# The first feed-forward block of a decoder: its weights quantised inside the cross-attention, its three passes in one stage, and maxima over partitions by transposes

## The edit

The three weight matrices are loaded at the start of the cross-attention into a buffer that now lives through the layer, and each step of a cross-attention tile ends with one of 24 pieces of their quantising (three matrices, two halves, four parts). The four-tile loop of the cross-attention is unrolled, and the copy of the second group of transposed weights stands ahead of the residual sum. The weight stage keeps the 36 transposes, copies them in nine wide copies on ScalarE and VectorE, and holds the reduction of x over partitions. The three passes are one stage without loops: the maxima of the gate are taken per block and chunk, those of the product per pair of chunks, the maxima over partitions go through two transposes on TensorE, the scales of up and product are formed together, and TensorE projects the first block of the third pass ahead of them. `SG`, `U`, `OQ` and tiles of other stages lie in the same buffer.

```diff
@@ -1011,7 +1011,16 @@
         def tile(n):
             return bass.ds(n, 1)
 
+        def every(step):
+
+            for n in range(NT):
+                step(n, n % 2)
+
         with nc.Block() as block:
+            @block.sync
+            def _(sp):
+                env.f0_weights.load(sp, A)
+
...
                     keep_turned(n, u, 0)
                     if before_end(n, 1):
                         maxima(n + 1, v, 0)
+                    keep_turned(n, u, 1)
                     if after_start(n, 1):
                         add(n - 1, v)
-                    keep_turned(n, u, 1)
                     if before_end(n, 1):
...
                     if before_end(n, 1):
                         normalise(n + 1, v, 2)
-
-                tiles(dve, step)
+                    weights.quantise(dve, n - 3)
+
+                every(step)
...
@@ -1381,15 +1395,22 @@
         sem = ctx.enter_context(semaphores(nc, name))
         sb = lambda n, s, d=F32: ctx.enter_context(nc.sbuf_tensor(name + n, s, d))
         most, allmost, inv = sb("most", [P, 1]), sb("allmost", [P, 1]), sb("inv", [P, 1])
-        reduced, spread, chain = sem("reduced"), sem("spread"), sem("chain")
+        row, wide = sb("row", [1, 1]), sb("wide", [1, P])
+        reduced, turned, widened, spread, chain = sem("reduced"), sem("turned"), sem("widened"), sem("spread"), sem("chain")
+        ROW, BACK = env.banks[0:1, 6, 0:P], env.banks[:, 7, 0:1]
         with nc.Block() as block:
             @block.vector
             def _(dve):
                 step = Steps(dve, chain)
-                dve.tensor_reduce(most[:], amax, AX.X, ALU.max).then_inc(reduced, 1)
+                dve.tensor_reduce(most[:], amax, AX.XY, ALU.max).then_inc(reduced, 1)
+                dve.wait_ge(turned, 1)
+                step.then(dve.tensor_reduce(row[:], ROW, AX.X, ALU.max))
+                dve.tensor_copy(wide[:], row[:].broadcast_to((1, P))).then_inc(widened, 1)
                 dve.wait_ge(spread, 1)
                 if unit is not None:
-                    step.then(dve.tensor_tensor(allmost[:], allmost[:], unit, ALU.mult))
+                    step.then(dve.tensor_tensor(allmost[:], BACK, unit, ALU.mult))
+                else:
+                    step.then(dve.tensor_copy(allmost[:], BACK))
                 step.then(dve.tensor_scalar(scale, allmost[:], 1.0 / QMAX, 1e-12, ALU.mult, ALU.max))
                 step.then(dve.reciprocal(inv[:], scale))
                 if unit is not None:
@@ -1397,69 +1418,116 @@
                 else:
                     step.then(dve.tensor_copy(factor, inv[:]))
 
+            @block.tensor
+            def _(pe):
+                pe.wait_ge(reduced, 1)
+                pe.transpose(ROW, most[:], env.ident[:]).then_inc(turned, 1)
+                pe.wait_ge(widened, 1)
+                pe.transpose(BACK, wide[:], env.ident[0:1, 0:1]).then_inc(spread, 1)
+
...
+class Ffn0Weights:
+
+
+
...
+        self.scale, self.inv = (ctx.enter_context(nc.sbuf_tensor("f_" + n, [P, 3 * self.nb], F32)) for n in ("scale", "inv"))
+        self.loaded = [sem(f"loaded{k}") for k in range(3)]
+        self.quantised = sem("quantised")
+        self.steps = 0
+
+    def load(self, sp, A):
...
+    def quantise(self, dve, n):
+
+        if not 0 <= n < 24:
+            return
+        k, half, part = n // 8, n % 8 // 4, n % 4
+        cols = slice(6 * D * k + 3 * D * half, 6 * D * k + 3 * D * half + 3 * D)
+        blocks = slice(self.nb * k + self.nb // 2 * half, self.nb * k + self.nb // 2 * half + self.nb // 2)
+        w, s, v = self.W[:, cols], self.scale[:, blocks], self.inv[:, blocks]
+        b = w.rearrange("p (n k) -> p n k", k=32)
+        wide = lambda a: a.unsqueeze(2).broadcast_to((P, self.nb // 2, 32))
+
+        def done(ins):
+            self.steps += 1
+            ins.then_inc(self.quantised, 1)
+
+        if part == 0:
+            dve.wait_ge(self.loaded[k], 16)
+            if half:
+                dve.wait_ge(self.quantised, self.steps)
+            dve.nop(nofuse=True)
+            done(dve.tensor_reduce(s, b, AX.X, ALU.max, apply_absolute_value=True))
+        elif part == 1:
+            dve.wait_ge(self.quantised, self.steps)
+            done(dve.tensor_scalar(s, s, 1.0 / 7.0, 1e-12, ALU.mult, ALU.max))
+            dve.wait_ge(self.quantised, self.steps)
+            done(dve.reciprocal(v, s))
+            dve.wait_ge(self.quantised, self.steps)
+            done(dve.tensor_tensor(b, b, wide(v), ALU.mult))
+        elif part == 2:
+            dve.wait_ge(self.quantised, self.steps)
+            done(dve.tensor_scalar(w, w, MAGIC, MAGIC, ALU.add, ALU.subtract))
+        else:
+            dve.wait_ge(self.quantised, self.steps)
+            done(dve.tensor_tensor(b, b, wide(s), ALU.mult))
+
...
+def stage_ffn0_weights(nc, env, unit_x, scale_x):
+
+
+    with ExitStack() as ctx:
...
+            "turned", "kept", "act_kept", "free_again", "reduced", "spread", "chain"))
+        most, allmost = sb("most", [P, 1]), sb("allmost", [P, 1])
+        W = env.room
+        Wg, Wu = (W[:, k * 6 * D:(k + 1) * 6 * D].rearrange("p (m c) -> p m c", c=D) for k in range(2))
+        Wd = W[:, 12 * D:18 * D].rearrange("p (m c) -> p m c", c=F0)
+        gu, down = env.wguT[:].rearrange("p c k n -> p (c k n)"), env.wdT[:].rearrange("p c n -> p (c n)")
+
+        turns = [(w, m, c) for c in range(CH) for w in (Wg, Wu) for m in range(M0)] + [(Wd, m, c) for c in range(M0) for m in range(CH)]
+        copies = [gu[:, 512 * n:512 * n + 512] for n in range(6)] + [down[:, 512 * n:512 * n + 512] for n in range(3)]
+        with nc.Block() as block:
+            @block.vector
+            def _(dve):
...
+                for n in range(1, 9, 2):
+                    dve.wait_ge(turned, n + 1)
+                    dve.tensor_copy(copies[n], env.banks[:, n % 8, :]).then_inc(kept, 1)
+                step = Steps(dve, chain)
+                dve.wait_ge(spread, 1)
+                step.then(dve.tensor_scalar(unit_x, allmost[:], 1.0 / QMAX, 1e-12, ALU.mult, ALU.max))
+                step.then(dve.reciprocal(scale_x, unit_x))
+                dve.wait_ge(kept, 4)
+
             @block.gpsimd
             def _(pool):
                 pool.wait_ge(reduced, 1)
                 pool.partition_all_reduce(allmost[:], most[:], P, RMAX).then_inc(spread, 1)
 
-
...
-
-        turns = [(w, m, c, env.wguT[:, c, k, m * P:(m + 1) * P]) for k, w in enumerate((Wg, Wu)) for c in range(CH) for m in range(M0)]
-        turns += [(Wd, m, c, env.wdT[:, c, m * P:(m + 1) * P]) for c in range(M0) for m in range(CH)]
-        with nc.Block() as block:
-            @block.sync
-            def _(sp):
-                sp.dma_start(Wg, A["L0_ffn_w_gate"].rearrange("(m p) c -> p m c", p=P)).then_inc(loaded[0], 16)
...
-                    step.then(dve.tensor_tensor(b, b, wide(v), ALU.mult))
-
-                    step.then(dve.tensor_scalar(w, w, MAGIC, MAGIC, ALU.add, ALU.subtract))
-                    step.then(dve.tensor_tensor(b, b, wide(s), ALU.mult))
-
             @block.scalar
             def _(act):
...
-                for n, (src, m, c, _) in enumerate(turns):
-                    if n % (len(turns) // 3) == 0:
-
-                        pe.wait_ge(quantised, 6 * (n // (len(turns) // 3) + 1))
-                    if n % 4 == 0 and n >= 32:
-                        pe.wait_ge(kept, n // 4 - 7)
+                for n, (src, m, c) in enumerate(turns):
+                    if n == 32:
+                        pe.wait_ge(free_again, 1)
                     mm = pe.transpose(env.banks[:, n // 4 % 8, (n % 4) * P:(n % 4 + 1) * P], src[:, m, c * P:(c + 1) * P], env.ident[:])
                     if n % 4 == 3:
...
-        stage_scale(nc, env, "f0x_", env.amax[:], None, s_x, f_x)
-
...
-        x_int, g_done, g_kept, g_maxed = sem("x_int"), sem("g_done"), sem("g_kept"), sem("g_maxed")
-        with nc.Block() as block:
+        stage_ffn0_weights(nc, env, s_x, f_x)
...
+        with ExitStack() as inner, nc.Block() as block:
+            buffer = env.room[:, 0:M0 * BLK]
+            SG = buffer.rearrange("p (u m n) -> p u m n", u=2, m=M0)
+            U = buffer.rearrange("p (m n) -> p m n", m=M0)
+
             @block.vector
             def _(dve):
+
                 dve.memset(magic[:], MAGIC)
                 step = Steps(dve, x_int)
                 for b in range(NBLK):
                     x = env.XT[:, :, BLK * b:BLK * (b + 1)]
                     step.then(dve.tensor_scalar(x, x, f_x, MAGIC, ALU.mult, ALU.add))
                     step.then(dve.tensor_scalar(x, x, MAGIC, None, ALU.subtract))
-                with dve.Fori(0, NBLK) as b:
-                    dve.wait_ge(g_kept, M0 * b + 2 * M0)
-                    dve.tensor_reduce(most_h[:, bass.ds(b, 1), 0], H[:, :, bass.ds(BLK * b, BLK)], AX.XY, ALU.max,
-                                      apply_absolute_value=True).then_inc(g_maxed, 1)
-
-            @block.scalar
-            def _(act):
```

(161 more changed lines are left out.)

169 lines of the change are left out of this document (47 added, 122 removed).

## The program it belongs to

```python
xn = _layernorm(x, ln_gamma, ln_beta)                      # cross-attention
...
attn = jax.nn.softmax(scores, axis=-1)
...
def act_qdq(x):                                            # feed-forward
    qmax = 2.0 ** (ACT_BITS - 1) - 1.0
    scale = jnp.maximum(jnp.max(jnp.abs(x)) / qmax, 1e-12)
    return jnp.clip(jnp.round(x / scale), -qmax - 1.0, qmax) * scale
def lpbq_dequant(w):
    O, I = w.shape
    qmax = 2.0 ** (W_BITS - 1) - 1.0
    wb = w.reshape(O, I // BLOCK, BLOCK)
    s = jnp.maximum(jnp.max(jnp.abs(wb), axis=-1, keepdims=True) / qmax, 1e-12)
    wq = jnp.clip(jnp.round(wb / s), -qmax - 1.0, qmax) * s
    return wq.reshape(O, I)
x = act_qdq(x)
up = act_qdq(x @ lpbq_dequant(w_up).T)
gate = act_qdq(x @ lpbq_dequant(w_gate).T)
sig = fixed_qdq_u16(jax.nn.sigmoid(gate))
gate = act_qdq(gate * sig)
o = act_qdq(gate * up)
return o @ lpbq_dequant(w_down).T
```

## The kernel as it stood

| what | us |
|---|---|
| median of 3 runs | 2369.62 |
| profiled execution, its time / span | 2369.14 / 2367.4 |
| TensorE, VectorE, ScalarE, GpSimd busy | 1863.1, 1633.8, 1122.2, 623.5 |
| cross-attention, start of a tile to the next: in the loop / in the unrolled tiles at the end | 10.84 / 10.67 |
| quantising one third of the weights (6 VectorE operations, 128x1536) | 1.75, 0.19, 0.45, 1.76, 0.96, 1.76 |
| last VectorE operation of the cross-attention ends | 1159.34 |
| first matmul of the gate pass starts | 1200.72 |
| last matmul of the gate pass ends / first of the up pass starts | 1285.45 / 1292.74 |
| granted TensorE clock, 1020 to 1100 / 1180 to 1250 / 1385 to 1450 | 1.00 / 0.82 / 0.86 |

### One profiled run, no edit

How to read it: one execution, slowest core, us unless ns; L and a number is a source line. 1 busy time by engine, 2 the same in 40 slices (tenths; PEclk the granted TensorE clock), 3 DMA queues, 4 the chain that set the end, 5 groups by cost and what they waited for, 6 DMA issues and landing times. The chain is left out here.

```text
span 2367.4 us, 30692 instructions
## 1 busy us (share of the span) xinstructions
PE 1863.1 (79%) x8954; PEld 1080.2 (46%) x8954; DVE 1633.8 (69%) x3875; ACT 1122.2 (47%) x3049; POOL 623.5 (26%) x957
## 2 busy tenths in 40 slices
PE   7699999999958499999578969796876010299998
PEld 4244444444326266666433424673442000166765
DVE  3677868777713377777643968665886688689996
ACT  1366667666743255656324857331114442245443
POOL 5023132231110011111000630242333000057775
PEclk9799999999989799999889989998998555599999
DMA  8426154071012300000100000003001200100000
GB/s 185 67 41 96 28 86 77 14 121 30 2 66 68 114 1 0 0 0 0 40 0 0 0 0 0 1 0 100 1 1 28 45 0 1 33 10 14 16 17 18
DMA packets 56997, 78.37 MB, mean 33 GB/s; under 512 B 21294, under 2 KB 46245, under 8 KB 53157
## 3 DMA queue, kind: packets, MB, share of 16 engines
q1 hardware_dynamic: 54553, 76.43, 15.1%
q10 hardware_dynamic: 2316, 0.40, 0.1%
HBM read 49.31 MB, written 27.10 MB: 32 GB/s over the span
## 5 line engine op out<-in xcount | busy, mean ns | idle before, releaser
L540 DVE TENSOR_REDUCE nm<-banks 128x1 f32<-128x512 f32 (+3 forms) x608 | 368.8, 655 | 145.1 <-PE banks L734 119.6
L480 ACT ACTIVATE PT<-banks 128x512 f32<-128x512 f32 (+3 forms) x768 | 345.3, 493 | 206.4 <-PE banks L747 190.3
L747 PE MATMUL banks<-Qs,Ks 99*128 99x512 bf16 (+3 forms) x768 | 249.5, 331 | 25.3 <-DMA Qs<-nmT 14.9
L730 PE MATMUL banks<-Ks,Qs 96*128 96x512 bf16 (+3 forms) x768 | 236.7, 339 | 18.8 <-DVE nm L540 10.1
L1166 ACT ACTIVATE Pr<-banks,nmx 128x77 f32<-128x77 f32 x512 | 158.7, 328 | 90.4 <-DVE nmx L1040 87.3
L412 POOL TENSOR_SCALAR_AFFINE_SELECT PT<-PT 128x512 f32<-128x512 f32 x128 | 81.2, 635 | 392.1 <-ACT PT L480 392.1
L1494 PE MATMUL banks<-XT,wguT 128*128 x384 | 169.5, 604 | 18.4 <-DVE XT L1508 11.1
L762 PE MATMUL banks<-PT,V 128*32 128x512 f32 (+3 forms) x1536 | 163.7, 498 | 0.0
L2459 PE MATMUL banks<-wguT,h_xqT 128*128 128x352 f32 x512 | 160.9, 468 | 0.1
L747 PEld LDWEIGHTS banks<-Qs,Ks 99*128 99x128 bf16 x768 | 73.6, 98 | 187.4 <-ACT PT L480 122.4
L1215 PE MATMUL banks<-G,xnT 128*128 (+2 forms) x384 | 151.9, 520 | 0.9 <-ACT xnT L1175 0.9
(11 more groups left out here) (358 smaller groups left out, 3937.3 us busy)
## 6 DMA issues: line engine op xcount, KB each, us to landing
parts_d<-part SPq DMA_DIRECT2D x96, 128.0 KB, 2.4
Qs<-parts_d SPq DMA_DIRECT2D x96, 128.0 KB, 5.2
Ks<-parts_d SPq DMA_DIRECT2D x16, 384.0 KB, 9.8
vw_d<-vws SPq DMA_DIRECT2D x32, 154.0 KB
VW<-vw_d SPq DMA_DIRECT2D x4, 1152.0 KB
X<-in_x_dram SPq DMA_DIRECT2D x4, 1024.0 KB, 10.5
Ks<-parts_d SPq DMA_DIRECT2D x16, 256.0 KB, 6.3
out_dram<-vt_xo SPq DMA_DIRECT2D x32, 128.0 KB, 1.7
```

The source lines that it names most:

```text
L480: act.activation(PT[:, K % 3, h, 0:n], scores_at(G, k, h)[:, 0:n], ACT.Exp, scale=HD0 ** -0.5).then_inc(exp_done, 1)
L540: dve.tensor_reduce(out, a, AX.X, ALU.max, negate=True).then_inc(s_maxed, 1)
L730: mm = pe.matmul(o[:, a * stride:a * stride + k1 - k0], Qs[0:ROWS, G % NG, h, t * P:(t + 1) * P], Ks[0:ROWS, G % NG, h, k0:k1], start=True ...
L747: mm = pe.matmul(o[:, 0:q1 - q0], Ks[0:ROWSM, G % NG, h, j * P:(j + 1) * P], Qs[0:ROWSM, G % NG, h, q0:q1], start=True, stop=True)
```

## A guess before measuring

Stages with barriers between them put gaps on the path; TensorE nearly fills the cross-attention. Weights minus 28, passes minus 4, product's maxima into third pass minus 14, unrolling minus 4, warmth minus 2: minus 52, giving 2318 us, range 2304 to 2334.

## Measured

The edit saved 2.3% of the run time.

The kernel with the change takes 2315.76 us (median of 4 runs, 2308.38 to 2318.99) against 2369.11 us in the same comparison: a ratio of 0.9771, 95% interval 0.9746 to 0.9797, so 53.35 us less. The profiled execution is the fastest of the four (2308.38 us), 7.4 us under the median. It is 60.7 us shorter than the profiled one of before; 57.5 us of that lie in the stages that the change touches.

The account below looks back on a forecast made before the run.

Parts of the forecast that it names:

- The quantising fits VectorE's holes.: Cross-attention tiles: quantising in 24 parts of an estimated 0.5 to 1.45 us fits VectorE's 1.54 us idle time per tile.
- Minus 28 for the weights, 11 us staying.: Last cross-attention maximum to first scaling of XT: 39.7 us falls by 28; 36 transposes, reduction and two barriers stay, about 11.
- Minus 4 between gate and up.: Gate and up passes: TensorE's 7.29 us gap shrinks to about 4 and the table load leaves the path, minus 4 us.
- Minus 14 from the product's maxima into the third pass.: Last product maximum to first rounding: 15.3 us becomes about 7; TensorE's early block keeps some 6 more; minus 14 us.
- The last maxima and the longer final scale cancel.: End of the third pass and final scale: the last maxima and the longer final scale about cancel.
- Moving the copy ahead of the sum is worth nothing; unrolling 0.17 us a tile, 4 us.: Cross-attention: copy order only moves TensorE's wait, worth nothing; unrolling 24 tiles saves 0.17 us each, minus 4 us.
- A warmer TensorE, minus 2.: TensorE's clock: resting less, TensorE may start warmer, minus 2 us.
- The strongest way to a slower kernel: Cross-attention: added parts and unrolled code stretch 32 tiles by 2 us each, costing 64 us, time 2382 us; slower 0.02.

## Afterwards

### Why the prediction was right, and which terms were off

The change took 53.35 us off 2369.11 us (ratio 0.9771). The main cause is the weights: from the last maximum of the cross-attention to the first scaling of the feed-forward input passed 39.66 us before and 10.07 us after. Of these 29.6 us, 20.9 are the quantising: with it alone put back behind the cross-attention the stretch took 30.98 us and the kernel 2334.07 us. The other 8.7 us no run took apart. The rows show two things: VectorE's idle time ahead of this work fell from 6.17 us (barrier and load) to 1.52 us (barrier alone), so by these rows the early load is worth 4.65 and not the 6.17 that the prediction put down to it; and GpSimd's reduction, for which VectorE waited 6.01 us behind the transposes, now runs beside them.

- *"The quantising fits VectorE's holes."* Right. TensorE sets the pace of a cross-attention tile, and VectorE waited about 1.5 us for it before the first copy of each tile. The largest of the 24 parts takes 1.50 us, and the copy behind it starts at once. Tiles with and without a part take 10.61 or 10.62 us, and a kernel with no quantising at all still took 354.10 us for the cross-attention against 353.96 with it. Work of 24.6 us, as it measured when put behind the cross-attention, vanished into idle time of an engine that is not the bottleneck there.
- *"Minus 28 for the weights, 11 us staying."* Measured minus 29.6, 10.07 staying. What stays is two chains side by side: 36 transposes of 6.68 us with their copies, and GpSimd's reduction, which starts at 1153.87, 5.6 us after VectorE's maximum, and ends at 1154.25. The Trainium skill's page "GPSIMD Engine Reference", section "Instruction dispatch", says that the first call of a kernel freshly loaded onto GpSimd pays a load of about 6 us; the traces agree: 5.7 to 6.1 us from the entry MODIFY_POOL_CONFIG to the reduction, and 0.5 us of waiting where no such entry stands.
- *"Minus 4 between gate and up."* Too small: gate and up together shrank by 6.33 us. TensorE's gap fell from 7.29 to 2.77 us, where about 4 was forecast. By VectorE's rows 2.5 us lie ahead of the gate's last maximum, whose last operation takes 0.69 us where one over the whole block took 3.35; 0.3 us lie between it and the first rounding of the gate; and 3.6 us from there to the last product maximum. In that last part the table load (1.28 us) no longer stands ahead of the first sigmoid, as forecast, and TensorE's granted clock in the first 19 us was 1.00 instead of 0.88. No run takes these apart.
- *"Minus 14 from the product's maxima into the third pass."* Measured minus 9.47 to the first rounding and minus 4.89 behind it, 14.4 together. The runs show the shares: with GpSimd's reduction in place of the two transposes the stretch grew by 3.5 us, so by difference the rest of the 9.5, about 6, belongs to the three small stages and their barriers that are gone. With TensorE's first block moved behind the transposes the third pass ended 4.5 us later, where some 6 were forecast for it. That block only just fits into TensorE's rest of 10.14 us: in the kernels with the sum put first again and with the loop put back, where the up pass began at a granted clock of 0.84 and 0.92, it ended 1.2 us too late and the stretch to the first rounding took 7.0 us instead of 5.82.
- *"The last maxima and the longer final scale cancel."* Nothing was saved at the maxima: the last block's three smaller reductions take 3.46 us in a row where one took 3.35. The final scale grew by 0.48 us, since there GpSimd's reduction had only cost a wait of 0.48 us and the two transposes cost more.
- *"Moving the copy ahead of the sum is worth nothing; unrolling 0.17 us a tile, 4 us."* The sizes were off; the cross-attention lost 7.69 us. The wait did move, from 0.49 us before the third transposes to 0.40 us before the next ones, as forecast, but with the old order put back the tile took 10.67 instead of 10.62 us and the last step 10.46 instead of 9.77, some 2.4 us that the prediction had at nothing. Putting the loop back raised its tiles from 10.62 to about 10.87, so unrolling is worth 0.17 us a tile by the old order, the 4 us forecast, and 0.25 by the new one. A further 1.7 us come from the first tile (granted clock 0.76 before, 1.00 after), and 0.65 are lost ahead of it. The first tile is not the change's doing: the kernel with the change and its quantising put behind took the 11.87 us of before for it.
- *"A warmer TensorE, minus 2."* Not seen where it was to be expected first. The gate pass, from the first scaling to its last matmul, takes 86.87 us after and 86.45 before. The granted clock in the weights' stretch rose from 0.50 to 0.69, and TensorE still waited 3.42 us for the scaled input before the pass. In the up pass the term may be there: a kernel with the change that was granted 0.84 instead of 1.00 in the first 19 us took 91.66 us from the first rounding of the gate to the last product maximum, 1.8 more than the 89.90 after the change. But two of the seven traced kernels with the change began that pass at 0.84 and 0.92, so a warm start is not a sure effect of it.

So the changed stages add up to 57.5 us in the profiled execution, for 52 forecast; between the medians it is 53.35. Only the fastest execution after the change was traced, and the unchanged stages vary: behind the changed ones the altered kernels took 876.3 to 881.2 us, against 874.9 there and 873.0 before. That the sum of 52 lies so near to 53.35 is in part luck. The mechanisms of the two large terms are right, but the terms for the passes and the cross-attention came out 2.3 and 3.7 us too small, and the unchanged stages gave some of that back.

The strongest way to a slower kernel, parts and unrolled code stretching each tile by 2 us, needed VectorE or the instruction stream to become the limit; the tile got 0.2 us shorter, and VectorE still waits 0.86 us for scores in each.

### What to carry to other kernels

Where a preparation stands between two stages on an engine that waits for another one inside the stage ahead, cut it into pieces smaller than the wait and put one at the place of the wait: pieces of 0.55 to 1.5 us in a hole of 1.5 us made 20.9 us disappear. Read the price of a reduction over partitions from what its engine did just before: GpSimd's cost 0.5 us of waiting when it had run nothing else since its last reduction and 4.7 to 6.1 us when it had, so in this kernel two transposes win only in the second case; at the final scale, where GpSimd had been idle since, the stretch grew by 0.48 us. Work done ahead in a wait is safe only as long as it ends within it: the early block of the third pass delayed the scales by 1.2 us in the kernels where TensorE came to it late. A copy that moves ahead of other work on a full engine moves the wait more than it removes it: check which step then ends last.

### What the runs showed of the hardware that was not expected

The first tile of the cross-attention took 11.87 us in three kernels (before, quantising behind, sum first), 11.38 in one (GpSimd's reduction) and 10.19 in four others (after, no quantising, first block late, loop back), with no line of code that divides them so. The windows view gives the clock that was granted to TensorE in its first transposes and scores, for the kernel before and then for the kernel after:

```profile
811.00:818.00 7.00, 6.45 (x21) 3.89 (x22) 3.01 (x6) 2.35 (x14) 0.00 (x0) 0.76 0.00 0
```

```profile
807.00:813.00 6.00, 5.68 (x24) 3.41 (x25) 3.57 (x10) 2.95 (x19) 0.00 (x0) 1.00 0.00 0
```

0.76 against 1.00, behind the same wait of TensorE for the first normalised scores (3.47 us in both). A second case is the end of the kernel with the sum ahead: after waits of 0.88 and 1.03 us the clock was 0.72 for the last 20 products, which took 6.17 us, while the kernel before, with the same order and waits of 0.88 and 1.02, kept 1.00 and took 4.49. A third is the start of the up pass, behind a wait of TensorE of 1.72 and one of 0.62 us in each of the kernels with the change: 1.00 in the first 19 us in five of them, 0.84 with the sum ahead and 0.92 with the loop back. These two ran on another chip than the four other altered kernels, and whether that or chance divides them is not shown. So a stage whose TensorE has just waited differed by up to 1.8 us between traces of the same stage, and differences of that size between single traces say nothing of an edit.
